# Graph network in one launch: attention messages and the 64-channel spline convolution put into one stage, with two halves of the corner sums

### What does this kernel compute?

```python
# attention layer (2 heads, 32 channels each)
alpha = ee / jnp.maximum(denom[dst], 1e-09)
msg = jax.nn.softmax(en * r_feat * alpha, axis=-1)
g_agg = jax.ops.segment_sum(msg, dst, num_segments=n)
g_sum = jnp.sum(g_agg, axis=1)
rst = (feat + g_sum) @ W1 + b1
...
# spline convolution: 8 corners of a cell of a 5x5x5 grid, per edge
def spline_conv(x, row, col, basis, idx, W, b):
    z = jnp.einsum('ni,kio->nko', x, W).reshape(N * K, Fout)
    gathered = z[col[:, None] * K + idx]
    msg = jnp.einsum('es,eso->eo', basis, gathered)
    out = jax.ops.segment_sum(msg, row, num_segments=N)
...
h = jnp.ones((N, 1), x.dtype)
h = jax.nn.elu(spline_conv(h, row, col, basis, idx, stn1_w, stn1_b))
h = jax.nn.elu(spline_conv(h, row, col, basis, idx, stn2_w, stn2_b))   # 64 channels to 64
h = jax.nn.elu(h @ stn3_w + stn3_b)
t = h @ stn4_w + stn4_b
```

### What was edited?

The message stage takes in the 64-channel convolution: each turn of the loop handles one group of both. The messages have two buffers in place of four, exponentials and softmax are made in place, and the load of a group waits for the message sums of two groups earlier. ScalarE makes both one-hots, by Abs and Relu of the distance to the column number. VectorE leaves out the last addition of the corners: it hands TensorE two halves, and two matmuls per tile add them up in a PSUM tile per group, which VectorE adds to the nodes' sums in SBUF. The message sums are added to h at the end, in place of a stage of its own. The tent convolution works out its corners in its own stage, four groups at a time, no longer in the second sum. The 32-channel convolution keeps its order (`Corners.sum` has the three steps of before).

```diff
+    def put_part(self, dve, of, part, b):
+
+        dve.sem_inc(self.seen, 1)
+        dve.tensor_copy(self.now[b][:], of[:, part * T:part * T + T]).then_inc(self.ready, 1)
+
...
-        tent = Tent(k, ph, 4 * T)
...
-                    if b == 0:
-
-                        four = bass.ds(i * (4 * T), 4 * T)
-                        head = k.head_s[:, four, :]
-                        tent.corners(dve, c, head[:, :, UV:UVW], head[:, :, 7], k.tent_w[:, four, :], k.tent_i[:, four])
...
+        tent = Tent(k, ph, 4 * T)
+        tent_w, tent_i = sb(k, ph, "tent_w", [LO, 4 * T, 4]), sb(k, ph, "tent_i", [LO, 4 * T], I32)
         spare = Spare(k, ph)
+
+        def cells(dve, c, i):
+            head = k.head_s[:, bass.ds(i * (4 * T), 4 * T), :]
+            tent.cells(dve, c, head[:, :, UV:UVW], head[:, :, 7], tent_i[:])
+
...
+                        indices.put_part(dve, tent_i, (b + 3) % 4, (b + 3) % 4)
+                        if b == 0:
+
+                            cells(dve, c, i + 1)
...
+                        if b == 3:
+                            tent.corners(dve, c, tent_w[:])
...
+class Corners:
+
+
+    STEPS = 3
+
+    def __init__(self, C):
+        self.C = C
+
+    def corner(self, g, a, b, d, n):
+        C, span = self.C, Convolution.SPAN
+        return window(g[:], (a * 15 + b * 3 + d) * C, [(span * C, T), (C, n), (1, C)])
+
+    HALVES = 2
+
+    def halves(self, dve, c, at, weights, msg):
+
+        corner, C = self.corner, self.C
+        for n in range(4):
+            v = corner(at, n // 2, n % 2, 0, 2)
+            m = dve.tensor_tensor(v, v, last(weights[:, :, 2 * n:2 * n + 2], C), ALU.mult)
+        c.after(m)
+        for n in range(4):
+            to = corner(at, n // 2, n % 2, 0, 1)
+            m = dve.tensor_tensor(to, to, corner(at, n // 2, n % 2, 1, 1), ALU.add)
+        c.after(m)
+        for a in range(2):
+            m = dve.tensor_tensor(msg[:, a].unsqueeze(2), corner(at, a, 0, 0, 1), corner(at, a, 1, 0, 1), ALU.add)
+        return m
+
...
-def message_phase(k, a, dest):
+def message_phase(k, a, dest, conv, shift):
+
+
+
 
     nc = k.nc
-    H = T * HEADS
+    H, C = T * HEADS, conv.C
     with phase(nc) as ph:
-        prod = [sb(k, ph, "prod", [LO, T, D_HID]) for _ in range(4)]
-        turned16 = [sb(k, ph, "turned16", [LO, T, LO], BF16) for _ in range(4)]
-        factor = [sb(k, ph, "factor", [LO, T, 6], BF16) for _ in range(2)]
-        hot_d = [sb(k, ph, "hot_d", [LO, T, LO]) for _ in range(4)]
-        exps = [sb(k, ph, "exps", [LO, T, D_HID]) for _ in range(2)]
-        msg = [sb(k, ph, "msg", [LO, T, D_IN]) for _ in range(4)]
+
+        prod = [sb(k, ph, "prod", [LO, T, D_HID]) for _ in range(2)]
+        turned16 = [sb(k, ph, "turned16", [LO, T, LO], BF16) for _ in range(2)]
+        hot_d = [sb(k, ph, "hot_d", [LO, T, LO]) for _ in range(2)]
+        msg_d = [sb(k, ph, "msg_d", [LO, T, D_IN]) for _ in range(2)]
         alpha = [sb(k, ph, "alpha", [LO, H]) for _ in range(2)]
         below = [sb(k, ph, "below", [LO, H]) for _ in range(2)]
         total = sb(k, ph, "total", [LO, H])
         factor_p = [pb(k, ph, f"factor_p{b}", [LO, 512]) for b in range(2)]
         acc_p = pb(k, ph, "acc_p", [LO, 4, 512])
         acc = acc_p[:].rearrange("p a (h f) -> p (a h) f", f=D_IN)
-        chosen, hot, picked, weighed, exped, based, summed, own, fetched, seen = ph.sems(
-            "chosen", "hot", "picked", "weighed", "exped", "based", "summed", "own", "fetched", "seen")
-        loaded = [ph.sem(f"loaded{b}") for b in range(4)]
+        picked, weighed, exped, based_d, summed_d, hot_made, own, fetched, seen = ph.sems(
+            "picked", "weighed", "exped", "based_d", "summed_d", "hot_made", "own", "fetched", "seen")
+        loaded = [ph.sem(f"loaded{b}") for b in range(2)]
         per_head = lambda x: x[:].rearrange("p t (h f) -> p (t h) f", h=HEADS)
+
+        got = [sb(k, ph, "got", [LO, T, conv.SPAN * C]) for _ in range(2)]
+        hot_s, msg_s = sb(k, ph, "hot_s", [LO, T, LO]), sb(k, ph, "msg_s", [LO, 2, T, C])
+        lo_now = sb(k, ph, "lo_now", [LO, 2, T])
+        sum_p = [pb(k, ph, f"sum_p{b}", [LO, T, C]) for b in range(2)]
+        hot, based_s, summed_s, asked, stepped = ph.sems("hot", "based_s", "summed_s", "asked", "stepped")
+        asked_p, fetched_a = ph.sems("asked_p", "fetched_a")
+        gathered = Landings(ph, "gathered", 2)
+        indices = Indices(k, ph, None, 2)
+
+        spline, corners = Spline(k, ph, 4 * T), Corners(C)
+        weight, index = sb(k, ph, "weight", [LO, 4 * T, 8]), sb(k, ph, "index", [LO, 4 * T], I32)
+
+        def cells(dve, c, i):
+            head = k.head_s[:, bass.ds(i * (4 * T), 4 * T), :]
+            spline.cell(dve, c, head[:, :, UVW:SRC])
+            spline.index(dve, c, head[:, :, 7], index[:])
+
         with nc.Block() as block:
             @block.sync
             def _(sp):
                 with sp.Fori(0, QUADS) as i:
                     for b in range(4):
-
-                        sp.wait_ge(summed, i * 4 + (b + 3))
+                        g, b2 = i * 4 + b, b % 2
+
+                        sp.wait_ge(summed_d, g + 1)
                         sp.sem_inc(fetched, 1)
-                        sp.dma_start(prod[b][:], group(a.prods, i * 4 + b)).then_inc(loaded[b], 16)
-                        sp.dma_start(turned16[b][:], group(a.turned, i * 4 + b)).then_inc(loaded[b], 16)
+                        sp.dma_start(prod[b2][:], group(a.prods, g)).then_inc(loaded[b2], 16)
+                        sp.dma_start(turned16[b2][:], group(a.turned, g)).then_inc(loaded[b2], 16)
+
+            @block.gpsimd
+            def _(pool):
+                with pool.Fori(0, G // 2) as i:
+                    for b in range(2):
+
+                        pool.wait_ge(indices.ready, i * 2 + (b + 1))
+                        pool.sem_inc(asked, 1)
+                        gather(pool, got, conv.table, indices, i, b, gathered)
 
             @block.tensor
             def _(pe):
-                clear_sums(k, acc_p, 4).then_inc(summed, 4)
-
-                def sums(g, b):
+                clear_sums(k, acc_p, 4).then_inc(summed_d, 1)
+                nc.tensor.matmul(sum_p[1][:].rearrange("p t f -> p (t f)"), k.zero16[:, 0:LO], k.zero16[:],
+                                 start=True, stop=True).then_inc(summed_s, 1)
+
+                def sums(g, b2):
                     load_blocks(k, pe, k.of_dst, g)
-                    pe.wait_ge(based, g + 2)
+                    pe.wait_ge(hot_made, g + 2)
+                    pe.wait_ge(based_d, g + 2)
                     for t in range(T):
-                        m = nc.tensor.matmul(at_block(acc, block_of(k, pe, t)), hot_d[b][:, t, :], msg[b][:, t, :],
+                        m = nc.tensor.matmul(at_block(acc, block_of(k, pe, t)), hot_d[b2][:, t, :], msg_d[b2][:, t, :],
                                              start=False, stop=False)
-                    return m
+                    m.then_inc(summed_d, 1)
 
                 with pe.Fori(0, QUADS) as i:
                     for b in range(4):
-                        g = i * 4 + b
-                        pe.wait_ge(chosen, g + 1)
-                        pe.wait_ge(loaded[b], i * 32 + 32)
+                        g, b2 = i * 4 + b, b % 2
+
+                        pe.wait_ge(weighed, g)
+                        pe.sem_inc(asked_p, 1)
+                        pe.wait_ge(loaded[b2], i * 64 + (b // 2 + 1) * 32)
                         for t in range(T):
-                            m = nc.tensor.matmul(factor_p[b % 2][:, 6 * t:6 * t + 6], turned16[b][:, t, :],
-                                                 factor[b % 2][:, t, :], start=True, stop=True)
+                            of = a.factor16[:, bass.ds(g * T + t, 1)].rearrange("p a s h -> p (a s h)")
+                            m = nc.tensor.matmul(factor_p[b2][:, 6 * t:6 * t + 6], turned16[b2][:, t, :], of, start=True, stop=True)
                         m.then_inc(picked, 1)
+
                         pe.wait_ge(hot, g + 1)
-                        sums(g - 2, (b + 2) % 4).then_inc(summed, 1)
-                sums(G - 2, (G - 2) % 4)
-                sums(G - 1, (G - 1) % 4)
-                close_sums(k, acc_p, 4).then_inc(summed, 1)
+                        pe.wait_ge(based_s, g + 1)
+                        for t in range(T):
+                            for n in range(2):
+                                m = nc.tensor.matmul(sum_p[b2][:, t, :], hot_s[:, t, :], msg_s[:, n, t, :], start=n == 0, stop=n == 1)
+                        m.then_inc(summed_s, 1)
+                        sums(g - 1, 1 - b2)
+                sums(G - 1, (G - 1) % 2)
+                close_sums(k, acc_p, 4).then_inc(summed_d, 1)
 
             @block.vector
             def _(dve):
                 c = Chain(dve, own)
 
-                def softmax(b):
-
-                    ex = exps[b % 2]
+                def softmax(g, b2):
+
+                    dve.wait_ge(exped, g + 2)
```

(186 more changed lines are left out.)

61 lines of the change are left out of this document (18 added, 43 removed).

### What did one profiled run look like?

The page is one execution under the profiler, slowest core; times in us unless marked ns, Lnnn a source line. Parts: engine busy times, 40 slices in busy tenths (PEclk is TensorE's granted clock), DMA queues, the critical chain, the costliest instruction groups (busy, mean ns, idle before and its releaser), DMA issues. The chain is left out here.

```text
span 11136.6 us, 166196 instructions
## 1 busy us (share of the span) xinstructions
PE 5765.3 (52%) x38753; PEld 4330.7 (39%) x38894; DVE 7055.3 (63%) x17175; ACT 2350.1 (21%) x5158; POOL 7529.5 (68%) x10729
## 2 busy tenths in 40 slices
PE   4333244444689997666666742222354444753232
PEld 3322244333444443555555722222224444332232
DVE  6555576665544442788887767777656666655555
ACT  0000022222145553222227910000031111310000
POOL 3888888886088884787760046666438888148887
PEclk8555555555599996666665555555565555865555
DMA  6332222221566663333332369999622222887777
GB/s 195 112 111 75 60 60 64 63 62 43 185 226 238 238 237 97 80 82 82 81 76 86 107 260 362 367 364 363 247 92 46 46 46 46 277 286 220 219 225 198
DMA packets 894011, 1760.59 MB, mean 158 GB/s; under 512 B 486088, under 2 KB 486397, under 8 KB 889006
## 3 DMA queue, kind: packets, MB, share of 16 engines
q0 software_dynamic: 317952, 1023.05, 29.8%
q1 hardware_dynamic: 536750, 598.12, 16.4%
q10 hardware_dynamic: 39168, 138.04, 3.1%
HBM read 1150.21 MB, written 611.50 MB: 158 GB/s over the span
## 5 line engine op out<-in xcount | busy, mean ns | idle before, releaser
L1417 POOL DMA_INDIRECT got<-corners,now x1664 | 1834.3, 1102 | 1707.1 <-DVE now L1674 945.4
L1417 POOL DMA_INDIRECT got<-node_rows,now x1664 | 1664.7, 1000 | 815.8 <-issue 750.5
L1749 PE MATMUL acc_p<-msg,hot_s 128*128 128x64 f32 (+1 forms) x3328 | 757.9, 413 | 2006.5 <-DVE msg L1731 2006.5
L1749 PEld LDWEIGHTS acc_p<-msg,hot_s 128*128 128x128 f32 x3328 | 725.3, 330 | 2040.5 <-issue 2040.5
L1313 PE MATMUL made_p<-weights,turned 128*128 128x320 bf16 (+3 forms) x7571 | 1409.1, 315 | 42.2 <-ACT z L1279 25.4
L147 POOL MEMSET spare<- 128x192 f32 x4944 | 1377.5, 279 | 2.4
L1417 POOL DMA_INDIRECT got<-patches,now x832 | 897.7, 1079 | 401.7 <-DVE now L1405 265.4
L889 POOL DMA_INDIRECT d_rows<-row x832 | 936.9, 1126 | 185.9 <-issue 151.8
L659 POOL DMA_INDIRECT s_rows<-row_now,pos_i x784 | 846.8, 1080 | 154.7 <-issue 123.0
L1313 PEld LDWEIGHTS made_p<-weights,turned 128*128 128x128 bf16 (+1 forms) x7595 | 634.3, 97 | 774.4 <-issue 343.2
L1279 ACT COPY z<-made_p 128x384 f32<-128x384 f32 (+3 forms) x1495 | 751.7, 507 | 702.2 <-PE made_p L1313 620.3
(11 more groups left out here) (399 smaller groups left out, 12178.1 us busy)
## 6 DMA issues: line engine op xcount, KB each, us to landing
corners<-z SPq DMA_DIRECT2D x245, 960.0 KB
corners<-z SPq DMA_DIRECT2D x98, 864.0 KB
d_rows<-empty ACTq DMA_DIRECT2D x32, 1586.0 KB
row<-d_rows SPq DMA_DIRECT2D x104, 488.0 KB
corners<-z SPq DMA_DIRECT2D x49, 672.0 KB
s_rows<-empty ACTq DMA_DIRECT2D x32, 962.0 KB
row<-s_rows SPq DMA_DIRECT2D x104, 296.0 KB
got<-node_rows,now POOLq DMA_INDIRECT x1664
```

Source lines behind the costliest of these rows:

```text
L1417: pool.indirect_dma_start(out=to[b][:, t, :], out_offset=None, in_=table, in_offset=bass.IndirectOffsetOnAxis(ap=indices.now[b][:, t:t + 1 ...
L1749: m = nc.tensor.matmul(at_block(acc, block_of(k, pe, t)), hot_s[b2][:, t, :], msg[b2][:, t, :], start=False, stop=False)
```

### What were the times without the change?

| what | value |
|---|---|
| time, median of 3 runs | 11147.09 us (11143.39 to 11149.47) |
| the profiled execution's own time | 11138.42 us |
| its span | 11136.6 us |
| TensorE (PE) busy | 5765.3 us, 52% |
| VectorE (DVE) busy | 7055.3 us, 63% |
| ScalarE (ACT) busy | 2350.1 us, 21% |
| GpSimd (POOL) busy | 7529.5 us, 68% |
| moved by DMA | 1760.59 MB, mean 158 GB/s |

### What was expected?

The prediction took one closed chain per group, from load to message sums, to bound the merged stage: 27.2 us per turn, 2830 us against 1972, so 860 us more. It forecast 12,010 us, range 11,720 to 12,330.

### What happened to the run time?

Change in run time: +9.5%.

The kernel after takes 12201.55 us (median of 8 runs, 12196.13 to 12206.88) against 11144.73 us for the one before on the same chip (8 runs, 11134.02 to 11149.47). The ratio is 1.0949, 95% interval 1.0937 to 1.0961: slower by 1057 us.

What follows compares the result with a forecast made beforehand.

Steps and rivals of the forecast that it cites:

- The closed chain: Merged stage, two buffers: load waits for the previous turn's message sums; factors, alphas, convolution products, 16 matmuls and message sums follow.
- Products and matmuls alone exceed the time before: Merged turn: products and adds 8.5 us, halves 7.3, message sums 3.6; 19.4 us, 2018 us in all, over 1972.
- The load, 4.5 us: Merged turn: a 512 KB load beside a gather, estimated 4.5 us, 1.4 us at the gathers' rate, the rest guessed latency.
- Factors and alphas, 1.3 us: Merged turn, between load and products: factors and alphas take 1.3 us, as read from the message stage before.
- Handovers and the softmax, 2 us: Merged turn: handovers, and the softmax that delays the message sums in some turns, add about 2 us.
- Both stages of before: Convolution at 14.06 us and message stage at 4.90 us per group, over 104 groups: 1462 + 510 = 1972 us.
- Moving the tent corners: Tent work moves between stages where VectorE has idle time: worth nothing.
- The sum: All links of a merged turn: 27.2 us, 2830 us for the stage, so 860 us more than before.
- The way it could have been faster: TensorE's clock doubles in the mixed stage, load 1.5 us, handovers free: 16.8 us per turn, about 10,920 us; faster, chance 0.05.

### Why was the prediction right?

The main cause is shown: in the merged stage a group's load was issued only behind the last matmuls of TensorE's turn and landed only as the gather of the same turn ran out, and the factors, alphas and products of the next turn waited for it. One turn took 30.3 us and 104 turns 3133 us, where the two stages apart had taken 1999 us. With only the load of the transposed one-hots moved one turn ahead the turn took 21.0 us and the kernel 11239.67 us in place of 12201.55; with the factors taken ahead of the sums as well and ScalarE's one-hots put in the order in which their buffers come free, it took 10798.63 us, less than the 11144.73 us before the change, with all of the work still in it.

- **The closed chain (right).** The forecast was that load, factors, products and halves, the 16 matmuls and the message sums follow each other in one closed chain. The trace shows that: no engine is busy for as much as half of the stage, and each of them waits for another one about once per turn. What the forecast did not see is that the gather, asked for when the halves are made, drains beside the matmuls and largely decides when the load lands: in every fourth turn the message sums waited about 2.6 us for the softmax, the load went out that much later, and the turn still took its 30 us.
- **Products and matmuls alone exceed the time before (right).** 8.5 + 7.3 + 3.6 us were forecast; the trace has 8.5 us (6804.22 to 6812.70), 6.85 us (the next matmuls start at 6819.70) and 3.6 us.
- **The load, 4.5 us (too low).** It was 8.7 us from issue to first use in the turn shown, and TensorE waited 8.4 us for it on average. The mis-sized term: 1.4 us were reckoned for moving the load's own 0.52 MB and 3.1 us of latency guessed, with nothing for the bytes of the gather beside it. That gather is asked for as soon as the halves are made, 9.8 us ahead of the load (first issue at 6813.76), and 2.58 of its 5.24 MB were still to move when the load was issued. With a quarter of the gather's bytes the wait was 4.1 us and the time 11784.25 us. The Trainium skill, page "DMA: Bandwidth & Descriptors", section "Issuing engines are not separate DMA queues", says that transfers of all issuing engines run on the same 16 DMA engines and interleave; the waits of 8.4 and 4.1 us agree.
- **Factors and alphas, 1.3 us (too low).** 8 factor matmuls had taken 0.38 us right behind other matmuls; behind the wait for the load they took 1.15 us, so the two came to 2.1 us. The change reads the factors at an address worked out per tile, and behind the wait a register instruction of about 55 ns runs ahead of each matmul; with the load moved ahead these ran during the message sums, and the matmuls took 0.38 us again.
- **Handovers and the softmax, 2 us (too high).** They came to about 0.8 us: 30.3 less 8.5, 6.9, 3.6, 8.4 and 2.1. Nearly all of it is the softmax, for which TensorE waited 69.9 us in the whole stage, in 27 of the turns; in the others it ended under the 16 matmuls. These 27 waits did not even lengthen their turns, since the wait for the load was shorter by about as much. With the last addition given back to VectorE, which takes 8 matmuls per group off TensorE, nothing was won (12230.48 us): TensorE then waited for the softmax instead.
- **The rest.** Both stages of before were put at 1972 us and took 1999. Moving the tent corners was put at nothing; the tent stage became 34.5 us shorter and some 45 us more went elsewhere, above all between the two stages that were merged. What shortened the tent stage was not tried.
- **The sum.** 27.2 us per turn were forecast and 30.3 measured: 3.9 more for the load, 0.8 more for factors and alphas, 1.2 less for handovers and the softmax and 0.4 less for the matmuls. The stage took 3133 us in place of 2830, 303 us more; less the 79 us won elsewhere and the 27 us by which the stages before were taken too short, that is 197 us, about the 192 us by which 12,010 us fell short of 12,202. That the total came so near is in part luck: the errors had both signs, and about a third of the 303 us was offset by what was won in other stages and by the two stages of before having taken longer than was put down.
- **The way it could have been faster** asked for TensorE's faster clock, a load of 1.5 us and free handovers. The granted clock stayed at 0.50 throughout the merged stage, the lower of its two levels (1.2 GHz), and even with a quarter of the gather the load took 4.1 us.

### What carries over to other kernels?

When two loops are merged, write down for each engine what its first instruction of turn g+1 waits for, and follow it back; if that comes round to turn g by way of every engine, the turn is the sum of the links and not the longest of them, whatever the busy shares promise. Cut the ring at its cheapest link: here one 256 KB load one turn ahead, in a buffer that was already free, was worth 962 us, and picking the next group's factors before this group's sums (with that load two turns ahead and ScalarE's order to match) another 441 us. And do not price a load on the ring by its own bytes alone: add what is left of the transfers in front of it. The Trainium skill, page "Perfetto Trace Analysis", section "Optimization Strategy", says that interleaving stretches of a kernel that differ in their most-contended engine may improve its performance; the runs here agree only once the order was mended (0.9695 of the time before, against 1.0949 without).

### What did the runs show of the hardware?

- A load of 512 KB, issued 9.8 us behind the start of a gather of 5.2 MB, kept TensorE waiting for 8.4 us on average; 2.58 MB of the gather were still to move at its issue in the turn read, and the factor matmuls that need it started 8.7 us later. Issued later behind the same gather, with 1.34 MB left, it was 5.9 us. Beside a gather of a quarter of the bytes the mean wait was 4.1 us.
- 8 small bf16 matmuls whose operand address comes from a register took 1.15 us right behind a wait for a transfer, and 0.38 us behind other matmuls, at the same granted clock of 0.50. Behind the wait the 8 register instructions (55 to 61 ns each) start between the matmuls; behind other matmuls they were done ahead. The difference, 0.77 us per turn or 80 us in 104 turns, is an estimate of what it cost; no run removes the register instructions.
- The granted clock was 0.50, the lower level (1.2 GHz), throughout the merged stage in the kernel after, with the load moved ahead and with the factors ahead, though its length went from 3133 to about 1740 us.
